# Attention with an FP4 feed-forward layer on one core: two projections swapped, V's bias moved, weight splits moved to VectorE, sums spread in seven units

**Profile.** The page is one execution under the profiler, slowest core; times in us unless marked ns, Lnnn a source line. Parts: engine busy times, 40 slices in busy tenths (PEclk is TensorE's granted clock), DMA queues, the critical chain, the costliest instruction groups (busy, mean ns, idle before and its releaser), DMA issues.

```text
span 1643.8 us, 30376 instructions
## 1 busy us (share of the span) xinstructions
PE 1510.0 (92%) x10402; PEld 808.6 (49%) x10402; DVE 1206.1 (73%) x2778; ACT 1321.9 (80%) x1758; POOL 929.9 (57%) x807
## 2 busy tenths in 40 slices
PE   3477779999999999999999999999999999999775
PEld 2322224555555555555555555555555555555565
DVE  4565567777777787777877777777777777666886
ACT  1178879888999888998889988899888998999321
POOL 4645456666676766667666766667666674111211
PEclk9999989999999999999999999999999999999988
DMA  3312222222222223222222122222322222111100
GB/s 100 67 43 56 65 61 58 62 69 66 72 54 66 69 66 72 61 58 69 71 67 63 56 69 72 66 64 58 66 71 66 68 54 59 41 40 40 48 24 17
DMA packets 235242, 99.23 MB, mean 60 GB/s; under 512 B 158545, under 2 KB 226257, under 8 KB 235089
## 3 DMA queue, kind: packets, MB, share of 16 engines
q1 hardware_dynamic: 234656, 96.45, 23.0%
q10 hardware_dynamic: 432, 0.85, 0.2%
HBM read 38.01 MB, written 25.69 MB: 39 GB/s over the span
## 4 chain that ended last, share of the span: by engine, by line
PE 79%; issue 5%; DVE 5%; ACT 5%; POOL 3%; DMA 1%; SPq 1%; POOLq 0%; DVEq 0%; ACTq 0%
PE bank L394 33%; PE pv L386 25%; PE scores L372 15%; ACT prob L557 4%; PE bank L400 4%; PE bank L461 3%; POOL rnorm L1008 2%; DMA osum<-inverse_sums 1%; DVE h_v L705 1%; DVE h_am L696 0%; DVE h_v L710 0%; DMA prob<-in_qkv_wT 0%; DVE h_v L708 0%; ACT h_e L605 0%; POOL ssqc L1005 0%
## 5 line engine op out<-in xcount | busy, mean ns | idle before, releaser
L557 ACT ACTIVATE prob<-scores 128x1024 f32<-128x1024 f32 x1024 | 993.4, 1027 | 85.3 <-PE scores L372 84.2
L386 PE MATMUL pv<-prob,vst 128*32 128x512 f32 x4096 | 499.2, 605 | 1.1 <-POOL vst L1018 1.1
L1008 POOL TENSOR_TENSOR rnorm<-ssqc,mhalf 128x32 f32<-128x32 f32 x64 | 363.9, 5685 | 5.3
L372 PE MATMUL scores<-qT,kT 64*128 64x512 f16 x2048 | 330.6, 387 | 37.2 <-ACT prob L557 34.8
L1032 POOL TENSOR_TENSOR ve<-mv,epsb 128x1 f32<-128x1 f32 x128 | 68.4, 534 | 404.5 <-DVE mv L806 344.7
L372 PEld LDWEIGHTS scores<-qT,kT 64*128 64x128 f16 x2048 | 80.1, 93 | 346.0 <-ACT prob L557 257.2
L386 PEld LDWEIGHTS pv<-prob,vst 128*32 128x32 f32 x4096 | 107.6, 110 | 261.8 <-issue 260.1
L229 POOL TENSOR_TENSOR qk<-rot_c,qk 128x512 f16<-128x512 f32 x112 | 131.7, 1198 | 178.3 <-ACT qk L583 169.3
L394 PE MATMUL bank<-wgu_hi,xqT_hi 128*128 128x352 f32 x512 | 192.4, 376 | 17.3 <-DVE xqT_lo L828 17.3
L394 PE MATMUL bank<-wgu_hi,xqT_lo 128*128 128x352 f32 x512 | 168.1, 328 | 0.0
L394 PE MATMUL bank<-wgu_lo,xqT_hi 128*128 128x352 f32 x512 | 167.5, 327 | 0.0
(11 more groups left out here) (85 smaller groups left out, 2759.5 us busy)
## 6 DMA issues: line engine op xcount, KB each, us to landing
attn_outT<-osb SPq DMA_DIRECT2D x64, 256.0 KB, 2.0
xT_s<-in_xT SPq DMA_DIRECT2D x64, 128.0 KB, 2.2
oraw<-attn_outT SPq DMA_DIRECT2D x128, 64.0 KB
osum<-inverse_sums SPq DMA_DIRECT2D x128, 64.0 KB
xb<-in_x SPq DMA_DIRECT2D x64, 128.0 KB, 2.5
out<-y SPq DMA_DIRECT2D x64, 128.0 KB, 1.9
h<-in_gate_up_w SPq DMA_DIRECT2D x11, 128.0 KB, 2.2
kT<-qk SPq DMA_TRANSPOSE x64, 3.2
```

The lines of the kernel that those rows point to most:

```text
L372: last = pe.matmul(scores[:, p, ab, :], kT[rows, k_pair + p, j * P:(j + 1) * P], qT[rows, q_pair + p, :], start=True, stop=True, tile_posi ...
L386: last = pe.matmul(pv[r:r + 2 * HD, :], vst[:, a % 2, j, hh, :], prob[:, (a * KB + j) % 3, hh, :], start=j == 0, stop=j == KB - 1, tile_po ...
L557: act.activation(prob[:, (a * KB + j) % 3, 2 * p:2 * p + 2, :], scores[:, p, :, :], ACT.Exp, scale=SM_SCALE).then_inc(S["act_exp"], 1)
L1008: pool.tensor_tensor(rnorm[:, t % 2, :], ssqc[:], mhalf[:].broadcast_to([P, 2 * H]), ALU.pow)\
```

**Starting point.**

| what | us |
|---|---|
| median time | 1649.34 |
| profiled execution | 1645.55 |
| its span | 1643.8 |
| TensorE busy, whole span | 1510.0 (92%) |
| ScalarE busy | 1321.9 (80%) |
| VectorE busy | 1206.1 (73%) |
| TensorE busy from 20 to 92 us (projections only) | 35.14 of 72 |
| TensorE busy from 140 to 280 us (weight units) | 111.07 of 140 |
| TensorE busy from 300 to 1500 us (full units) | 1196.61 of 1200 |
| attention projection in one full unit | 627.20 to 628.22 |
| attention outputs copied (line 591), first and last of 64 | 110.8 and 1531.3 |

**Reference program.**

```python
# x: (8, 1024, 256), 16 heads of 16
qkv = x @ qkv_w.T + qkv_b
q, k = rotate(q, sin, cos), rotate(k, sin, cos)
q, k = q / maximum(norm(q), 1e-12), k / maximum(norm(k), 1e-12)
attn = softmax((q @ k.T) * HD ** -0.5)
x = layernorm(x + (attn @ v) @ out_w.T + out_b)
# blocks of 16 along the last axis, rounded to FP4 (E2M1) and back
fp4_linear = lambda x, w: fp4_quant_dequant(x) @ fp4_quant_dequant(w).T
h = silu(fp4_linear(x, w_gate)) * fp4_linear(x, w_up)     # 704 wide
out = layernorm(x + fp4_linear(h, w_down))
```

**Modification.**

- TensorE, every unit: `qk_projection` comes ahead of `attention_projection`.
- TensorE, units 8 to 14: the two `output` calls that stood together between two `score` calls are spread, one between and one behind. From unit 15 their order is as it was.
- ScalarE, every unit from 8: `qk_high` (the float16 rounding of normalised queries and keys) moves from ahead of both halves of key block 4's exponentials to between them.
- ScalarE and VectorE: the rounded parts of weight tiles are copied by VectorE, not by ScalarE, right ahead of the subtraction that makes the rest.
- VectorE, units 0 to 7: `add_v_bias` moves from behind the rotation to right behind `normalise`.

```diff
@@ PE
-                    if m == 0 and ap is not None:
-                        output(ap, KB - 2)
-                        output(ap, KB - 1)
-                    if m > 0 and a is not None:
-                        output(a, 2 * m - 2)
-                        output(a, 2 * m - 1)
+                    owner = ap if m == 0 else a
+                    if owner is not None:
+                        output(owner, (2 * m - 2) % KB)
+                    if owner is not None and u >= C2:
+                        output(owner, (2 * m - 1) % KB)
                     if a is not None:
                         score(a, 2 * m + 1)
+                    if owner is not None and u < C2:
+                        output(owner, (2 * m - 1) % KB)
...
                     if m == 2:
                         down(t3, 0)
+                        qk_projection(ta, t3)
                         attention_projection(t1)
-                        qk_projection(ta, t3)
                         weight_transposes(weights[0])
@@ ACT
-            def exps(a, j):
+            def exps(a, j, parts=(0, 1)):
...
-                for p in range(2):
+                for p in parts:
...
-            def weight_high(w):
...
                 steps_of(tq, x_v[:], x_e[:], "vec_xq", "act_xe")
-                if u - 1 != W_LAST:
-                    weight_high(earlier[1])
                 exps(a, 3)
                 tanh(t2, 1)
+                exps(a, 4, (0,))
                 qk_high(tb)
-                exps(a, 4)
+                exps(a, 4, (1,))
                 h_high(t3, 1)
...
                 exps(a, 6)
-                weight_high(weights[0])
                 exps(a, 7)
...
-                if u == W_LAST:
-                    weight_high(weights[1])
@@ DVE
-            def weight_low(w):
+            def weight_parts(w):
...
                 if w < DC:
                     columns = slice(w * P, (w + 1) * P)
...
+                    hi, lo = wdn_hi[:, :, columns], wdn_lo[:, :, columns]
+                    wait(dve, "pe_wd", "a", w)
+                    dve.tensor_copy(hi[:, 0:4, :], first_half(BB)).then_inc(S["vec_wd"], 1)
+                    wait(dve, "pe_wd", "b", w)
+                    dve.tensor_copy(hi[:, 4:IC, :], second_half(BC)).then_inc(S["vec_wd"], 1)
+                    wait(dve, "vec_wd", "hi_a", w)
+                    dve.tensor_tensor(lo[:, 0:4, :], first_half(BB), hi[:, 0:4, :], ALU.subtract)\
+                       .then_inc(S["vec_wd"], 1)
...
                 else:
                     columns = slice((w - DC) * P, (w - DC + 1) * P)
-                    wait(dve, "act_wg", "hi", w - DC)
+                    wait(dve, "pe_wg", "t", w - DC)
+                    dve.tensor_copy(wgu_hi[:, :, columns], two_chunks(BC)).then_inc(S["vec_wg"], 1)
+                    wait(dve, "vec_wg", "hi", w - DC)
                     dve.tensor_tensor(wgu_lo[:, :, columns], two_chunks(BC), wgu_hi[:, :, columns], ALU.subtract)\
                        .then_inc(S["vec_wg"], 1)
...
                 if u < ATTN:
                     normalise(before)
+                    add_v_bias(tb)
                     rotate_sine(tb)
                     split_x(ta)
...
-                    add_v_bias(tb)
                     add_qk_bias(ta)
...
-                    weight_low(earlier[1])
+                    weight_parts(earlier[1])
...
-                weight_low(weights[0])
+                weight_parts(weights[0])
```

More of the change, by code:

```diff
@@ L155, in attention_and_fp4_ffn @@
             "act_xqT": ["hi"], "act_gate": ["t0", "t1"], "act_hT": ["a", "b"],
-            "act_wg": ["hi"], "act_wd": ["a", "b"],
             "vec_xs": ["lo"], "vec_qk": ["qk"], "vec_v": ["v"], "rot_s": ["rot_s"], "ssq": ["ssq"],
@@ L164, in attention_and_fp4_ffn @@
             "vec_c4": ["y", "stats", "aggr", "out"],
-            "vec_w": QUANT, "vec_wg": ["lo"], "vec_wd": ["a", "b"],
+            "vec_w": QUANT, "vec_wg": ["hi", "lo"], "vec_wd": ["hi_a", "hi_b", "a", "b"],
             "rot_c": ["rot_c"], "rot": ["rot"], "lo": ["lo_k", "lo_q"],
@@ L647, in _ @@
                 tq, t2, t3 = item(u, CQ), item(u, C2), item(u, C3)
-                weights, earlier = weights_of(u), weights_of(u - 1)
+                weights = weights_of(u)
                 if u < ATTN:
@@ L906, in weight_low @@
                     columns = slice(w * P, (w + 1) * P)
[L907 to L912, removed]
+                    hi, lo = wdn_hi[:, :, columns], wdn_lo[:, :, columns]
[6 more added lines that the diff above has]
+                       .then_inc(S["vec_wd"], 1)
+                    wait(dve, "vec_wd", "hi_b", w)
+                    dve.tensor_tensor(lo[:, 4:IC, :], second_half(BC), hi[:, 4:IC, :], ALU.subtract)\
+                       .then_inc(S["vec_wd"], 1)
                 else:
                     columns = slice((w - DC) * P, (w - DC + 1) * P)
-                    wait(dve, "act_wg", "hi", w - DC)
+                    wait(dve, "pe_wg", "t", w - DC)
+                    dve.tensor_copy(wgu_hi[:, :, columns], two_chunks(BC)).then_inc(S["vec_wg"], 1)
+                    wait(dve, "vec_wg", "hi", w - DC)
                     dve.tensor_tensor(wgu_lo[:, :, columns], two_chunks(BC), wgu_hi[:, :, columns], ALU.subtract)\
@@ L988, in _ @@
                 quantize_h(t2, 7)
-                weight_low(weights[0])
+                weight_parts(weights[0])
                 xqT_parts(tq)
                 if u == W_LAST:
-                    weight_low(weights[1])
+                    weight_parts(weights[1])
         @block.gpsimd
```

**Forecast.** Bounds: a VectorE chain in units 0 to 7, no full engine in 8 to 14, TensorE in 15 to 71. Sum: 1649 - 20 - 8 + 43 = 1664 us, range 1618 to 1686 us.

**Effect.** The kernel now needs 1.5% more time.

The changed kernel took 1670.24 us (median of four runs, 1668.31 to 1674.76) against 1649.39 us in the same comparison: a ratio of 1.0148, with a 95% interval from 1.0126 to 1.0171. The two medians by themselves differ by about 21 us, a quotient of 1.0126. The profiled execution took 1668.31 us, its span was 1666.5 us.

What follows compares the result with a forecast made beforehand.

Steps and rivals of the forecast that it cites:

- Early units: Units 0 to 7: moving V's bias starts each projection about 3 us sooner, seven steps giving 20 us.
- Weight units, 8 to 14: Units 8 to 14: sooner scores and some 0.4 us per weight tile off ScalarE take back 8 us.
- Full units, the split: Units 15 to 71: block 4's second exponential half ends 0.8 us later; TensorE stands 0.75 us; 57 units cost 43 us.
- Full units, the swap: Units 15 to 71: query/key projection waits for the split of h, behind the same exponential; little added.
- Hidden slack: Rival: TensorE in full units takes the later half without standing; about 1621 us; faster by over 0.3% given 0.38.

**Why the prediction was right, and which terms were off.**

The main cause: in each of the 49 full units from 15 to 64 TensorE, whose profile showed no idle time before, must now wait for another engine, and these units take 34.4 us more (0.70 us per unit): 0.52 us more in the ordinary unit, about 25 us in all, and about 9 us in single units that are longer still. Two edits do it, each by itself. With the query/key rounding between the two halves of block 4's exponentials, the second half ends later and TensorE stands 0.65 us before the second half of block 5's scores. With the query/key projection ahead of the attention projection, nothing covers the time in which VectorE still reads `h` from the bank that the projection needs. With only the rounding put back, the kernel took 1684.92 us and TensorE stood 0.88 us at the projection; with only the projections put back it took 1664.08 us and stood 0.65 us at the scores; with both put back it took 1643.3 us beside 1645.07 us of the kernel before, and the full unit was 22.72 us again, as before.

Point by point:

- Early units. The forecast took V's bias for the limit of units 0 to 7 and 20 us for its move. The unit fell from 10.15 to 7.03 us, and the first scores started at 65.60 us in place of 86.36 us. That term held. By the first copy of the attention output, a unit later, 17.6 us of it were left. V's bias was not moved by itself, so this rests on the timelines: with the bias out of its way the projection starts right behind the low part of x.
- Weight units, 8 to 14. This step failed. Spread sums were expected to bring scores sooner, and 8 us to come back; instead the kernel lost 5.8 us from the copy of unit 9's attention output to that of unit 15. ScalarE's copy of the finished output stands in its list between the exponentials of blocks 0 and 1. The last sum of the previous item was moved behind block 1's scores, and the second half of these waits for an exponential, so ScalarE stood 1.51 us at each of six copies, 9.0 us in all. With the sums together again the units from 9 to 13 took 83.9 us, not 93.6, and the kernel 1662.16 us. Nor did the scores come sooner on the whole: ScalarE waited 19.6 us for scores in these units with the sums spread, and 12.4 us with them together. The forecast looked at what TensorE's new order was to bring sooner (the scores) and not at what it puts later (the last sum). Without the spread only 3.0 us came back, not 8.
- Full units, the split. The forecast found the mechanism: the exponential's second half some 0.8 us later, 0.75 us of it paid by TensorE. The wait was 0.65 us, and a full unit grew by 0.52 us in the median (22.73 to 23.25) and 0.70 us in the mean. The forecast had exponential, rounding and exponential follow one another in 0.98 + 1.09 + 0.98 = 3.05 us; they took 2.89 us, from 622.13 to 625.02, each starting a little before the one ahead had ended. The count was off too: 57 units were charged, but the projection and the rounding end with the 64th tile, so it is 49. Together, and with the swap, 34.4 us in place of 43.
- Full units, the swap. The forecast added little for it, because the split of `h` comes behind the same exponential. With both in place that held: TensorE's waits for the low part of `h` sum to 1.2 us in 45 units, and the swap adds 4.4 us to the 49 units. Alone the swap is the dearer one, 1153.6 us for the 49 units against 1142.9 us for the split alone. The costs do not add: 40.7 and 30.0 us apart, 34.4 us together, since a TensorE that has stood 0.65 us for the exponential finds `h` already read. In one full unit of each trace VectorE is also sooner with `h`: its low part ends 1.71 us behind the start of block 5's scores, and 2.06 us in the kernel with the rounding put back.
- Hidden slack. The rival had full units absorbing the whole delay because matmul ends are modelled. They absorbed a part. With the projections put back and the rounding left between the halves, 0.65 us of wait made the ordinary unit 0.39 us longer; the other 0.26 us had most likely been a wait for `h` already, hidden before under the modelled end of the attention projection. The forecast's "any new wait is paid in full" was too strong for the ordinary unit, and single longer units made up for it: the mean is 0.61 us with the split alone and 0.70 us with both edits.
- Longer units. No term had them. In each of the three kernels run with the rounding between the halves, 17 to 21 of the 49 units are over 0.1 us longer than the median; in the three without it, the kernel before among them, 2 or 3. VectorE is busy 18.7 to 18.8 us per full unit in the former and 17.5 to 17.7 us in the latter. What makes just these units longer stays open.

So 1664 us lay close to 1670.24 us partly by luck, because errors offset: 14 us too good in the weight units, 2 us too good in the early ones, 9 us too bad in the full ones.

ScalarE starts nothing out of order in these rows: in the unit shown of the changed kernel the second half of the exponentials starts at 624.00, behind the rounding of 623.05, though its scores were there. The Trainium skill, "TensorE: Matmul & The Clock Gate", section "Architectural detail: the array is 16× 32×32, not 1× 128×128", says that ScalarE's and VectorE's queues are strictly first in, first out; the trace agrees.

**What to carry to other kernels.**

Where an engine is busy throughout, ask of each reordering what its next waits are and whether the work that stood ahead of them covered the wait: the 1.02 us attention projection looked movable and was the cover for a wait of 0.88 us. An instruction put between two halves costs whoever waits for the second half, even if the first comes sooner. The same edit can gain in one stage and lose in another (the split took some 7.5 us off units 9 to 13 and cost 30 us in the full ones), so cost it stage by stage, count its units, and undo edits together as well as one by one: with either one left in, the loss in the full units stayed.

**What the runs showed of the hardware that was not expected.**

Moving one ScalarE instruction, the rounding of queries and keys, some 1.6 us later in the unit changed how long VectorE's instructions take. VectorE's groups from 300 to 1366 us (busy us, mean ns, idle), first of the kernel before:

```profile
L713 DVE TENSOR_TENSOR x_v<-x_v,x_sc 128x256 f32<-128x256 f32 x47 | 63.3, 1347 | 0.0
...
L702 DVE TENSOR_SCALAR h_am<-h_am 128x44 f32<-128x44 f32 x47 | 9.8, 208 | 1.6
```

Then of the changed kernel:

```profile
L685 DVE TENSOR_SCALAR h_am<-h_am 128x44 f32<-128x44 f32 x45 | 31.5, 700 | 1.5
...
L696 DVE TENSOR_TENSOR x_v<-x_v,x_sc 128x256 f32<-128x256 f32 x45 | 18.8, 417 | 0.0
```

The same multiplication of 128x256 takes 1347 ns on average in one kernel and 417 ns in the other, and a scaling of 44 columns 208 and 700 ns. With the rounding alone put back it was 1366 and 187 ns, so the rounding's place does it. Long ones lie beside GpSimd's subtractions of the low parts, which start right behind the rounding and moved with it: in one full unit of each trace these ran from 624.62 to 626.94 before, with the multiplication at 625.83 taking 1.39 us, and from 624.18 to 626.46 after, with the multiplication at 623.82 taking 0.42 us and the scaling at 624.61 taking 0.76 us. The Trainium skill, "GPSIMD Engine Reference", section "1. Specifications", states that GpSimd's interfaces to SBUF are shared with VectorE; the rows fit that, but no run here took GpSimd's work away to show it.

In one unit of the changed kernel, 26.0 us long, that went further (timeline):

```profile
1068.56 2.55 POOL L229 TENSOR_TENSOR qk<-rot_c,qk 128x512 f16<-128x512 f32 x2 [3.99 <-ACT qk L584]
1068.61 1.15 DVE L681 TENSOR_SCALAR h_sc<-h_am 128x44 f32<-128x44 f32 x1
...
1071.63 0.76 PE L394 MATMUL bank<-wqkv_hi,xT_hi 128*128 128x512 f32 x1 [1.24 <-DVE hqT_lo L845]
...
1072.19 0.63 PE L394 MATMUL bank<-wqkv_hi,xT_lo 128*128 128x512 f32 x1
```

A scaling that takes 0.19 us in most units took 1.15 us, the low part of `h` came late, TensorE stood 1.24 us, and the matmuls behind it took 0.63 us where they take 0.39. The mean granted clock from 1071.60 to 1075.40 us was 0.59 of full speed, so most of that stretch ran at 1.2 GHz of the two levels 1.2 and 2.4 GHz; from 1075.50 it was 1.00 again. Elsewhere in the full units a 0.65 us wait did not lower it. The kernel with the sums together again has one such unit too, of 26.08 us.
